# A two-layer vision tower on one core: first softmax packed into 720 columns, embedding chunk by chunk, and new orders of steps

## The chip, the cores and the metric

The kernel runs on one core of one Trainium2 chip. The metric is the device time of one execution in microseconds; lower is better. A core has five engines with a queue of instructions each, which go in the order of the program: TensorE (PE, matmuls), VectorE (DVE), ScalarE (ACT), GpSimd (POOL) and SyncE (SP, which starts the DMAs). They wait for one another through semaphores.

## The reference

16 images of 3 x 96 x 96 become 576 tokens (36 per image) of 256 numbers, and two transformer layers follow.

```python
h = patches(x) @ W.T                                   # (16, 36, 768) @ (768, 256)
h = h + attn0(layernorm(h))      # 16 heads of 16, latent of 64 for k and v, causal softmax, scale 1/sqrt(16)
h = h + int8_linear(layernorm(h), rhs)                 # rows of h and columns of rhs rounded to int8
h = h + attn1(layernorm(h))      # 16 query heads of 64 with rotary positions, one k and v head, causal
h = h + nvfp4_ffn(layernorm(h), gate_w, up_w, down_w)  # 256 -> 1024 -> 256, blocks of 16 rounded to fp4
```

Only floating point values leave the kernel; the output is `h`, 576 x 256 in fp32.

## The kernel before

The 576 tokens are five tiles of up to 128 rows (tile 4 has 64), and for attention four groups of four images, 144 tokens each. Work is cut into named steps such as `xn0.3` (transpose the first normalization of tile 3) or `scores0.1` (first-layer scores of group 1). Four lists written out by hand, `PE_ORDER`, `ACT_ORDER`, `DVE_ORDER` and `POOL_ORDER` (lines 118 to 156), give the order of the steps on each engine; each step waits on semaphores for its inputs. `WARM` says before which steps TensorE runs how many small matmuls on zeroes (warmers, line 883), whose results nobody reads. TensorE writes most results to a ring of four PSUM banks; every result is a job in the order of `PE_ORDER`, and `begin` waits until the job four places earlier has been taken out of its bank.

What the steps of the change do:

- `embed.t` (line 929): six matmuls (K = 768 in chunks of 128) for tile t into a bank of S, or for tile 4 into the ring. `embed.0` waits for the six DMAs of the chunks. ScalarE copies each tile to `h` (line 474, tile 4 through line 456). An fp32 matmul shows in the trace as two passes.
- Normalization of a tile: VectorE's statistics (line 665), three small GpSimd operations (lines 399 to 404), ScalarE's scaling (line 488), TensorE's transpose (line 867).
- `ckv`, `q0`, `k0`, `v0`: latent, queries, keys and values of the first attention for half of the tokens (q and k) or a group (v). The keys are laid out per pair of heads, with zeroes for the other head of the pair, so that 32 rows of queries and 32 x 72 of keys make the scores of two heads.
- `scores0.g` (lines 990 and 997): eight products of an identity with the causal mask fill four banks, and 32 products of 36 query rows by 72 columns add scores. Two images stand side by side in the partitions, from 0 and from 64, so 72 of 128 partitions carry data, and each group takes 4 x 288 = 1152 columns.
- `shift0`, `exp0`, `prob0`: VectorE takes each row's maximum over 36 keys (`mx`, line 687) and subtracts it (line 689), ScalarE takes the exponential (line 526), VectorE sums (694), takes reciprocals (695) and multiplies (696). `pT0` (line 1006) is 16 transposes in four jobs, and `ctx0` the product with v.
- `wmax`, `wmaxT`, `wmaxB`, `wscale`, `wmul`, `wround`, `wadd`, `wT4`: the fp4 rounding of the three weights of the last linear block, in halves (VectorE lines 615 to 647, GpSimd lines 411 and 421). They depend only on the DMAs of the weights and fill gaps. `deq` makes their scales.
- `k1`, `kT1`: keys of the second attention. VectorE multiplies with cosine and sine (lines 679, 681), adds the two parts, written twice, to `k1r` (line 767), and TensorE transposes that (line 1060). `q1` and `qT1` are the same for queries, with GpSimd adding (line 426).
- `gate`, `hidden`, `fp4`, `hidT`, `down`: the last block. From `hidden.0` on it is the tail of the kernel.

## Time and profile before

| | |
|---|---|
| median of the runs | 202.03 us |
| all three runs | 204.22, 202.03, 201.95 us |
| the profiled execution | 203.82 us, span 201.9 us |
| VectorE busy | 153.9 us (76% of the span) |
| TensorE busy | 168.2 us (83%) in 2209 matmul records, of which 20.7 us in 453 warmers |
| ScalarE, GpSimd busy | 91.2 us (45%), 75.5 us (37%) |
| HBM | 9.53 MB read, 0.59 MB written |

The span goes from the first to the last instruction that the profiler recorded; the device time holds what lies around it too. Busy time is the time in which at least one instruction of the engine ran, so it says how full an engine is but not who waits for whom. That stands in the waits, in the chain of work that ended last, and in the timeline. Times of the rows are in us from the start of the span; "mean ns" is the mean length of one instruction of a group.

### The profile page before, as it was taken

What the parts mean: (1) busy time and instruction counts of PE and PEld (TensorE: products, weight loads), DVE (VectorE), ACT (ScalarE), POOL (GpSimd) and SP (SyncE); (2) the same over time, 40 slices, a digit from 0 to 9 for tenths busy, and PEclk for the clock granted to TensorE, in tenths of its full rate; (3) what the DMA queues carried; (4) which work ended last, traced back from release to release, by engine and by line L of the source; (5) the groups of instructions that cost most, each with busy time, mean ns of one, the idle gap of its engine ahead of it and who ended that gap; (6) DMA issues with size and microseconds to landing.
All of it is one profiled execution on the core that took longest, in us unless ns stands there. A gap on an engine that the chain in (4) does not pass through costs nothing.

```text
span 201.9 us, 5298 instructions
## 1 busy us (share of the span) xinstructions
PE 168.2 (83%) x2209; PEld 117.2 (58%) x2209; DVE 153.9 (76%) x328; ACT 91.2 (45%) x210; POOL 75.5 (37%) x98
## 2 busy tenths in 40 slices
PE   7799899789978898999899999897999970095954
PEld 7268656565666645576565867573768550033942
DVE  0013957999999889887896999795747599999971
ACT  2100629679594737455662362349532450035020
POOL 1003234632520644545524466700144314154560
PEclk9999999999999999999999999999699998569978
DMA  4899900023000000000000000000000000000011
GB/s 115 326 422 419 392 10 0 3 65 153 0 3 3 3 0 2 3 0 3 3 0 5 0 3 0 3 5 0 0 3 0 0 3 2 0 0 0 3 69 48
DMA packets 3127, 10.45 MB, mean 52 GB/s; under 512 B 608, under 2 KB 1312, under 8 KB 2464
## 3 DMA queue, kind: packets, MB, share of 16 engines
q1 hardware_dynamic: 2816, 10.12, 13.1%
q8 instruction: 17, 0.28, 0.6%
q14 instruction: 6, 0.05, 0.1%
q10 hardware_dynamic: 288, 0.00, 0.1%
HBM read 9.53 MB, written 0.59 MB: 50 GB/s over the span
## 4 chain that ended last, share of the span: by engine, by line
PE 40%; DVE 38%; POOL 7%; issue 5%; ACT 4%; DMA 4%; SPq 1%; DVEq 0%
PE ring L874 12%; PE ring L894 7%; DMA area_a<-in_emb 4%; PE S L929 4%; DVE w_magic L645 3%; POOL rope L426 2%; DVE mx L687 2%; DVE area_d L689 2%; DVE rsum L694 2%; DVE blk_h L637 2%; DVE blk_w L615 2%; DVE area_b L821 2%; DVE area_d L696 2%; PE ring L1111 2%; PE S L1081 2%
## 5 line engine op out<-in xcount | busy, mean ns | idle before, releaser
L399 POOL TENSOR_SCALAR ve<-mv 128x1 f32<-128x1 f32 x20 | 5.3, 264 | 53.1 <-DVE mv L666 52.7
L883 PE MATMUL ring<-warm_b 128*128 128x72 bf16 x453 | 20.7, 209 | 3.9 <-DVE area_b L821 1.7
L883 PEld LDWEIGHTS ring<-warm_b 128*128 128x128 bf16 x453 | 18.7, 107 | 6.2 <-DVE area_b L821 1.9
L874 PE MATMUL ring<-w_o_s,area_c 128*128 128x256 f32 (+1 forms) x80 | 19.5, 399 | 0.1
L432 POOL TENSOR_TENSOR area_b<-area_b,blk_h 128x1024 f32<-128x1024 f32 (+1 forms) x5 | 9.1, 1821 | 26.2 <-DVE blk_h L634 26.2
L929 PE MATMUL S<-area_a 128*128 128x256 f32 x48 | 16.4, 503 | 1.8 <-DMA area_a<-in_emb 1.7
L456 ACT ACTIVATE area_d<-ring 72x400 f32<-72x400 f32 (+1 forms) x32 | 13.1, 454 | 10.1 <-PE ring L1006 5.6
L488 ACT ACTIVATE xn<-h,neg_mr,rstd 128x256 f32<-128x256 f32 x20 | 11.6, 596 | 13.0 <-POOL neg_mr L404 12.9
L665 DVE BATCH_NORM_STATS2 st<-h 128x6 f32<-128x256 f32 x20 | 8.5, 426 | 11.5 <-ACT h L474 9.4
L874 PEld LDWEIGHTS ring<-w_o_s,area_c 128*128 128x128 f32 (+1 forms) x80 | 14.8, 190 | 3.3 <-issue 0.4
L894 PE MATMUL ring<-w_b_s,xnT 128*128 128x512 f32 (+1 forms) x40 | 16.5, 600 | 0.0
L411 POOL TENSOR_TENSOR wraw<-wraw,blk_w 128x1024 f32<-128x1024 f32 x6 | 11.5, 1933 | 10.4 <-DVE blk_w L717 10.4
L426 POOL TENSOR_TENSOR rope<-rope 128x512 f32<-128x512 f32 x9 | 11.4, 1274 | 10.3 <-DVE rope L681 10.3
L929 PEld LDWEIGHTS S<-area_a 128*128 128x128 f32 x48 | 11.1, 247 | 6.8 <-DMA area_a<-in_emb 5.2
L421 POOL TENSOR_TENSOR wq<-w_magic,blk_w 128x1024 bf16<-128x1024 bf16 x6 | 11.6, 1930 | 7.8 <-DVE w_magic L647 7.8
L438 POOL TENSOR_TENSOR wq<-wq,blk_h 128x1024 bf16<-128x1024 bf16 (+1 forms) x5 | 9.3, 1852 | 8.0 <-DVE wq L647 8.0
L401 POOL TENSOR_TENSOR rstd<-ve,mhalf 128x1 f32<-128x1 f32 x20 | 11.6, 580 | 1.7
L456 ACT ACTIVATE hid_T<-ring 128x1024 bf16<-128x1024 bf16 (+1 forms) x5 | 4.7, 939 | 14.5 <-PE ring L1145 13.9
L867 PE MATMUL ring<-ident_b,xq 128*128 128x128 bf16 (+1 forms) x10 | 1.5, 242 | 11.4 <-DVE xq L804 11.4
L687 DVE TENSOR_REDUCE mx<-S 128x32 f32<-128x1152 f32 (+1 forms) x8 | 8.7, 1088 | 2.2 <-PE S L997 1.2
L696 DVE TENSOR_TENSOR area_d<-area_d,rinv 128x1152 f32<-128x1152 f32 (+1 forms) x8 | 10.0, 1252 | 0.3
L894 PEld LDWEIGHTS ring<-w_b_s,xnT 128*128 128x128 f32 (+1 forms) x40 | 6.3, 179 | 6.7 <-issue 6.6
(170 smaller groups left out, 384.9 us busy)
## 6 DMA issues: line engine op xcount, KB each, us to landing
area_a<-in_emb SPq DMA_DIRECT2D x6, 416.0 KB, 7.3
w_b_s<-in_w_b SPq DMA_DIRECT2D x1, 1152.0 KB, 16.4
wraw<-in_gate_w SPq DMA_DIRECT2D x1, 1024.0 KB, 10.3
wraw<-in_up_w SPq DMA_DIRECT2D x1, 1024.0 KB, 14.0
w_o_s<-in_w_o SPq DMA_DIRECT2D x1, 1024.0 KB, 18.7
wraw<-in_down_w SPq DMA_DIRECT2D x1, 1024.0 KB, 4.8
w_a_s<-in_w_a SPq DMA_DIRECT2D x1, 576.0 KB, 8.5
w_o_rhs_s<-in_w_o_rhs SPq DMA_DIRECT2D x1, 512.0 KB, 12.1
```

Source lines behind the costliest of these rows:

```text
L401: pool.tensor_tensor(rstd[:, i:i + 1], ve[:, i:i + 1], mhalf[:, i:i + 1], ALU.pow).then_inc(pool_step, 1)
L411: pool.tensor_tensor(y, y, blk_w[:, 4, u * 64:(u + 1) * 64].unsqueeze(2).broadcast_to([P, 64, BLK]), ALU.mult).then_inc(wmuled, 1)
L421: pool.tensor_tensor(v, z, blk_w[:, 1, u * 64:(u + 1) * 64].unsqueeze(2).broadcast_to([P, 64, BLK]), ALU.mult).then_inc(wquant, 1)
L426: pool.tensor_tensor(rope[:, 2 * u, :], rope[:, 2 * u, :], rope[:, 2 * u + 1, :], ALU.add).then_inc(rope_sum, 1)
L456: last = act.activation(o, a, f, scale=s)
L488: act.activation(xn[:, i, :], h[:, i, :], ACT.Identity, bias=neg_mr[:, i:i + 1], scale=rstd[:, i:i + 1]).then_inc(xn_ready[n], 1)
L687: yield (dve.tensor_reduce(m_view, s_view, AX.X, ALU.max))
L696: dve.tensor_tensor(p_view, p_view, inv_view.unsqueeze(2).broadcast_to(shape), ALU.mult).then_inc((p_norm0, p_norm1)[layer], 1)
L874: last = pe.matmul(b[0:r, 0:n], lhs(c), rhs_of(c), start=(c == 0), stop=(c == chunks - 1))
L883: pe.matmul(ring[begun[0] % RING][:, 0:72], warm_b[:, :], warm_b[:, 0:72], start=True, stop=True)
L894: last = pe.matmul(b[p0:p0 + r, :], src[:, c, t * P:t * P + r], w[:, c, half * 512:(half + 1) * 512], start=(c == 0), stop=(c == DC - 1))
L929: last = pe.matmul(dst, emb_s[:, k, tok], emb_s[:, k, N:EMB], start=(k == 0), stop=(k == KC - 1))
```

## The change

It has these parts:

1. The lists of all four engines are new, and so is `WARM`: 100 warmers at the start instead of 60, and others moved.
2. `embed.0` now runs over the six chunks and, in each, over tiles 0, 1 and 2. `embed.4` makes two halves of 128 output columns, written to partitions 0 to 63 and 64 to 127 of its bank, and ScalarE takes it out with two copies.
3. The first scores: the first 32 query rows of each image and pair of heads go to one of the four 32-partition quarters (`quadrant`), in 2 x 288 columns. The last four query rows of all pairs go to a fifth block of 72 columns in each of two banks: GpSimd multiplies them with 0/1 masks into `q0L` (step `late0`), and one product per image and chunk makes them. A group now takes 2 x 360 = 720 columns, in two of the four banks of S, so that scores of the next group can be made while those of the last are read. `pT0` is ten transposes in three jobs.
4. `k1r` and line 767 go. TensorE makes the transposed sum: for each of two halves a product of the cosine part and one of the sine part with an identity, added in PSUM.
5. GpSimd sets once to zero the columns from 720 on of `prob`, which the second layer's transposes read; ScalarE makes two more small constants.

```diff
+QM = 32
+QL = SEQ - QM
+BLOCKS = HD0 // 4 + 1
+S0 = BLOCKS * W0
+def quadrant(c, j):
+    return (c + j) % 4
...
-    ("start", 0): 60, ("scores0", 0): 8, ("xn0", 3): 8, ("scores0", 1): 9, ("pT0", 0): 21, ("pT0", 1): 14,
...
+    ("start", 0): 100, ("xn0", 3): 13, ("scores0", 0): 9, ("pT0", 0): 11, ("k0", 1): 8, ("pT0", 1): 12,
...
-    "pT0": lambda g: [("pT0", 4 * g + j, "act") for j in range(4)],
+    "pT0": lambda g: [("pT0", 3 * g + j, "act") for j in range(3)],
+FIRST = 3
...
+            pool.memset(prob[:, :, DC * S0:2 * SLOTS * KS], 0.0).then_inc(pool_init, 1)
...
+                elif step == "late0":
+                    if i == 0:
+                        pool.wait_ge(d_cst, 16)
+                    for c in range(DC):
+                        wait_taken(pool, "q0", 2 * i + c)
+                        q = q0T[:, c, i * HALF:(i + 1) * HALF].rearrange("p (b q) -> p b q", q=SEQ)[:, :, QM:SEQ]
+                        m = cst[:, C_K4 + 4 * c:C_K4 + 4 * c + 4]
+                        pool.tensor_tensor(q0L[:, c, 8 * i:8 * i + 8, :].rearrange("p b (s q) -> p b s q", s=4),
+                                           q.unsqueeze(2).broadcast_to([P, 8, 4, QL]),
+                                           m.unsqueeze(1).unsqueeze(3).broadcast_to([P, 8, 4, QL]), ALU.mult).then_inc(q_late, 1)
...
-                    yield from shift(0, i, S[:, :, 0:8 * SEQ].rearrange("p j (n k) -> p j n k", k=SEQ),
+                    yield from shift(0, i, S[:, 2 * (i % 2):2 * (i % 2) + 2, 0:S0].rearrange("p c (n k) -> p c n k", k=SEQ),
...
-                    wait_taken(dve, "k1", i)
-                    dve.tensor_tensor(k1r[0:r, i % 2, :, :], km[:, 0, :].unsqueeze(1).broadcast_to([r, 2, HD1]),
-                                      km[:, 1, :].unsqueeze(1).broadcast_to([r, 2, HD1]), ALU.add).then_inc(k_rope, 1)
...
                 if step == "embed":
-                    dst = S[:, i, 0:DIM] if i < NT - 1 else begin("tok4", 0)[0:r, 0:DIM]
                     for k in range(KC):
                         if i == 0:
                             pe.wait_ge(d_emb[k], 16)
-                        last = pe.matmul(dst, emb_s[:, k, tok], emb_s[:, k, N:EMB], start=(k == 0), stop=(k == KC - 1))
-                    last.then_inc(pe_tok if i < NT - 1 else made["tok4"], 1)
+                        for t in (range(FIRST) if i == 0 else (i,)):
+                            if t < NT - 1:
+                                last = pe.matmul(S[:, t, 0:DIM], emb_s[:, k, t * P:(t + 1) * P], emb_s[:, k, N:EMB], start=(k == 0), stop=(k == KC - 1))
+                                if k == KC - 1:
+                                    last.then_inc(pe_tok, 1)
+                            else:
+                                b = begin("tok4", 0) if k == 0 else b
+                                for c in range(DC):
+                                    last = pe.matmul(b[c * r:(c + 1) * r, 0:P], emb_s[:, k, tok], emb_s[:, k, N + c * P:N + (c + 1) * P],
+                                                     start=(k == 0), stop=(k == KC - 1))
...
-                    for j in range(4):
-                        for e in (EVEN, ODD):
-                            pe.matmul(S[e:e + 64, j, 0:8 * SEQ], ident_b[0:SEQ, 0:64], cm_b[0:SEQ, 0:8, :], start=True, stop=True)
-                    for s in range(2):
+                    s = 2 * (g % 2)
+                    for c in range(DC):
+                        pe.matmul(S[:, s + c, 0:S0 - W0], sel_m[0:SEQ, :], cm_b[0:SEQ, :, :], start=True, stop=True)
+                    for bb in range(GB):
                         for c in range(DC):
                             for j in range(4):
-                                for e in (EVEN, ODD):
-                                    b = GB * g + 2 * s + e // ODD
-                                    col = (s * DC + c) * W0
-                                    last = pe.matmul(S[e:e + SEQ, j, col:col + W0], q0T[32 * j:32 * j + 32, c, b * SEQ:(b + 1) * SEQ],
+                                b, e = GB * g + bb, 32 * quadrant(c, j)
+                                pe.matmul(S[e:e + QM, s + c, bb * W0:(bb + 1) * W0], q0T[32 * j:32 * j + 32, c, b * SEQ:b * SEQ + QM],
+                                          kbd[32 * j:32 * j + 32, c, b, :, :], start=False, stop=True, skip_group_check=True)
+                    for c in range(DC):
+                        pe.matmul(S[:, s + c, S0 - W0:S0], sel_l[0:SEQ, :], cm_b[0:SEQ, 0:2, :], start=True, stop=True)
+                    pe.wait_ge(q_late, 2 * (g // 2) + 2)
+                    for bb in range(GB):
+                        for c in range(DC):
+                            b, e = GB * g + bb, 32 * bb
+                            last = pe.matmul(S[e:e + 4 * QL, s + c, S0 - W0:S0], q0L[:, c, b, :], kbd[:, c, b, :, :],
+                                             start=False, stop=True, skip_group_check=True)
...
-                    end(pe.transpose(b[:, 0:r], k1r[0:r, i % 2, :, :], ident[0:r, 0:r]), "kT1")
+                    for half in range(2):
+                        for s in range(2):
+                            last = pe.matmul(b[64 * half:64 * half + 64, 0:r], k1m[0:r, i % 2, s, :], ident[0:r, 0:r],
+                                             start=(s == 0), stop=(s == 1))
```

How the order moves, at two places. A row is a line, an operation and what it writes and reads, with x and a count for several alike; lines are those of the kernel that it is taken from. TensorE from its start to the first scores, before (883 warmers, 929 embedding, 867 transposes of the normalized tiles, 933 and 936 the weight maximum, 874 ckv, k0 and q0, 990 and 997 scores0.0):

```order
L883 MATMUL ring<-warm_b 128x72 x60
L929 MATMUL S<-area_a 128x256 x24
L867 MATMUL ring<-cst,xn 128x128 x6
L929 MATMUL ring<-area_a 64x256 x6
L874 MATMUL ring<-xnT,w_a_s 128x288 x2
L933 MATMUL ring<-cst,wmax 1x128 x2
L936 MATMUL ring<-wmax_all,ones 128x1
L874 MATMUL ring<-area_c,w_a_s 128x288 x2
L874 MATMUL ring<-xnT,w_a_s 128x288 x4
L883 MATMUL ring<-warm_b 128x72 x8
L990 MATMUL S<-cm_b,ident_b 64x288 x8
L997 MATMUL S<-area_c 36x72 x32
```

The same stretch now, up to k0 (919 is the warmer, 966 and 972 the embedding, 903 the transpose, 910 the products):

```order
L919 MATMUL ring<-warm_b 128x72 x100
L966 MATMUL S<-area_a 128x256 x24
L972 MATMUL ring<-area_a 64x128 x12
L903 MATMUL ring<-cst,xn 128x128 x2
L978 MATMUL ring<-cst,wmax 1x128
L981 MATMUL ring<-wmax_all,ones 128x1
L903 MATMUL ring<-cst,xn 128x128 x4
L919 MATMUL ring<-warm_b 128x72 x13
L903 MATMUL ring<-cst,xn 128x128 x2
L910 MATMUL ring<-xnT,w_a_s 128x288 x2
L903 MATMUL ring<-cst,xn 128x64 x2
L910 MATMUL ring<-xnT,w_a_s 128x288 x4
```

Tile 4's embedding moved ahead of all transposes, ckv.0 stands behind the transpose of tile 3, and q0 ahead of k0.

VectorE around the first softmax, before (717 the end of wscale.0, 687 and 689 shift0, 645 to 647 wround, 694 to 696 prob0):

```order
L717 TENSOR_SCALAR blk_w<-blk_w,gs 128x128
L687 TENSOR_REDUCE mx<-S 128x32
L689 TENSOR_TENSOR area_d<-S,mx 128x1152
L645 TENSOR_SCALAR w_magic<-wraw 128x1024
L646 TENSOR_SCALAR w_magic<-w_magic 128x1024
L647 TENSOR_SCALAR w_magic<-w_magic 128x1024
L694 TENSOR_REDUCE rsum<-area_d 128x32
L695 RECIPROCAL rinv<-rsum 128x32
L696 TENSOR_TENSOR area_d<-area_d,rinv 128x1152
```

And now (654 and 656 wmax.1, 684 to 686 wround.0, 744 wmaxT.1):

```order
L756 TENSOR_SCALAR blk_w<-blk_w,gs 128x128
L654 TENSOR_REDUCE blk_am<-wraw 128x128
L656 TENSOR_REDUCE wmax<-blk_am 128x1
L684 TENSOR_SCALAR w_magic<-wraw 128x1024
L685 TENSOR_SCALAR w_magic<-w_magic 128x1024
L686 TENSOR_SCALAR w_magic<-w_magic 128x1024
L726 TENSOR_REDUCE mx<-S 128x20
L728 TENSOR_TENSOR area_d<-S,mx 128x720
L744 TENSOR_REDUCE wmax_all<-ring 1x1
L733 TENSOR_REDUCE rsum<-area_d 128x20
L734 RECIPROCAL rinv<-rsum 128x20
L735 TENSOR_TENSOR area_d<-area_d,rinv 128x720
```

wround.0 moved from between shift0.0 and prob0.0 to ahead of both, wmax.1 from ahead of wscale.0 to behind it, and wmaxT.1 into the gap. On GpSimd late0.0 stands between the last st0 and wmul.0. In the tail, hidT.0 moved from between out1.3 and out1.4 to behind xn3.4.

## Rows read from the trace of the kernel before

**Rows 1.** The page's busy tenths, 40 slices of 5 us; PEclk is TensorE's clock.

```profile
DVE  0013957999999889887896999795747599999971
...
PEclk9999999999999999999999999999699998569978
```

**Rows 2.** Windows: length, busy us of each engine (x instructions), then of line 883.

```profile
34.00:139.50 105.50, 95.77 (x1563) 66.42 (x1561) 94.61 (x190) 61.31 (x153) 46.42 (x57) 1.00 0.04 12
...
34.00:139.50 105.50, 8.11 (x185) 6.88 (x183) 1.00 0.04 12
```

**Rows 3.** VectorE's timeline: start us, us, what [idle before it <-releaser].

```profile
34.00 1.36 DVE L687 TENSOR_REDUCE mx<-S 128x32 f32<-128x1152 f32 x1 [1.20 <-PE S L997]
...
138.62 0.83 DVE L696 TENSOR_TENSOR area_d<-area_d,rinv 128x648 f32<-128x648 f32 x1
```

**Rows 4.** Timeline of TensorE and its weight loads at the start.

```profile
0.98 3.78 PE L883 MATMUL ring<-warm_b 128*128 128x72 bf16 x60 [0.98 <-POOL warm_b L390]
...
12.30 10.22 PEld L929 LDWEIGHTS S<-area_a 128*128 128x128 f32 x38 [0.56 <-DMA area_a<-in_emb]
```

**Rows 5.** Timeline of ScalarE: the copies of tiles 0, 1 and 2.

```profile
13.63 0.38 ACT L474 ACTIVATE h<-S 128x256 f32<-128x256 f32 x1 [3.66 <-PE S L929]
17.78 0.38 ACT L474 ACTIVATE h<-S 128x256 f32<-128x256 f32 x1 [3.77 <-PE S L929]
20.37 0.38 ACT L474 ACTIVATE h<-S 128x256 f32<-128x256 f32 x1 [2.21 <-PE S L929]
```

**Rows 6.** The chain that ended last, 20 to 34.5 us: start us, us, what.

```profile
24.34 2.73 PE ring L929 x12
27.07 1.17 PE ring L874 x4
...
33.14 0.83 PE S L997 x53
```

**Rows 7.** TensorE's timeline: the product with v of the second attention, group 0.

```profile
104.62 1.25 PE L1127 MATMUL ring<-area_d,v 36*64 36x288 f32 x16
```

**Rows 8.** Groups by form of GpSimd, 0 to 140 us: count | busy us, mean ns.

```profile
L411 POOL TENSOR_TENSOR wraw<-wraw,blk_w 128x1024 f32<-128x1024 f32 x6 | 11.5, 1933 | 10.4 <-DVE blk_w L717 10.4
```

**Rows 9.** VectorE's timeline: weight rounding, and one rotation of queries.

```profile
36.66 0.68 DVE L645 TENSOR_SCALAR w_magic<-wraw 128x1024 uint16<-128x1024 uint16 x1
37.38 0.43 DVE L646 TENSOR_SCALAR w_magic<-w_magic 128x1024 uint16<-128x1024 uint16 x1
...
108.93 0.69 DVE L679 TENSOR_TENSOR rope<-ring,cst 128x512 f32<-128x512 f32 x1 [1.12 <-PE ring L894]
...
116.78 2.46 DVE L645 TENSOR_SCALAR w_magic<-wraw 128x1024 uint16<-128x1024 uint16 x1
```

**Rows 10.** Groups by form of VectorE and ScalarE, 0 to 140 us.

```profile
L696 DVE TENSOR_TENSOR area_d<-area_d,rinv 128x1152 f32<-128x1152 f32 x4 | 5.6, 1404 | 0.1
L689 DVE TENSOR_TENSOR area_d<-S,mx 128x1152 f32<-128x1152 f32 x4 | 5.4, 1358 | 0.1
L687 DVE TENSOR_REDUCE mx<-S 128x32 f32<-128x1152 f32 x4 | 5.4, 1349 | 1.2 <-PE S L997 1.2
...
L687 DVE TENSOR_REDUCE mx<-S 128x18 f32<-128x648 f32 x4 | 3.3, 828 | 1.0 <-PE S L1081 1.0
...
L695 DVE RECIPROCAL rinv<-rsum 128x32 f32<-128x32 f32 x4 | 1.4, 353 | 0.1
L767 DVE TENSOR_TENSOR k1r<-k1m 128x128 f32<-128x128 f32 x4 | 1.2, 293 | 0.1
L695 DVE RECIPROCAL rinv<-rsum 128x18 f32<-128x18 f32 x4 | 1.1, 266 | 0.1
...
L526 ACT ACTIVATE area_d<-area_d 128x1152 f32<-128x1152 f32 x4 | 4.7, 1168 | 2.4 <-DVE area_d L689 2.4
```

**Rows 11.** TensorE's timeline in the tail, and windows with its granted clock (0.53).

```profile
155.47 0.61 PE L1145 MATMUL ring<-ident_b,wq 128*128 128x128 bf16 x8
...
170.00:181.00 11.00, 4.22 (x22) 1.82 (x24) 10.44 (x20) 1.65 (x4) 4.24 (x2) 0.53 0.00 0
```

149 lines of the change are left out of this document (84 added, 65 removed), and 4 rows, old and new, of the table WARM.

## The prediction

> **What bounds the kernel now.** I read five views, in this order. The busy tenths [rows 1] show VectorE at 8 to 9 tenths in almost every slice from the seventh to the 28th, and hardly busy in the first three (a slice is 5 us). The windows of 34.0 to 139.5 us [rows 2] say it in numbers: of 105.5 us VectorE is busy 94.6, TensorE 95.8, and 8.1 of the latter are warmers, so 87.7 us are work. VectorE is the bound there (its rest is mostly gaps between instructions that wait for one another), and TensorE stands close behind it. This matters below. The stretch begins at 34.0 us, when the first softmax (line 687) stops waiting for scores [rows 3], and ends with the last normalization, 138.62 + 0.83 = 139.45 us [rows 3].
>
> The head, 0 to 34 us, is bound by embedding. The last chunk has landed at 12.3 us [rows 4] and tile 0 leaves PSUM at 13.63, but tile 2 only at 20.37 [rows 5] and tile 4 at 24.34 + 2.73 = 27.07 [rows 6]: the matmuls come tile by tile, each tile needing all six chunks. And they run slowly: 60 warmers end at 4.8 us [rows 4], TensorE then idles between chunks, and tile 1, whose operands are all there, takes 17.78 - 13.63 = 4.15 us, but tile 2, the same twelve passes, 20.37 - 17.78 = 2.59 us, 216 ns a pass [rows 5]. I read this as TensorE at 1.2 GHz until shortly before the end of tile 1 and at 2.4 GHz after it, though the row of the granted clock shows it full from the first slice [rows 1]; a pass at half rate is then 432 ns. From tile 2 on, the chain of waits [rows 6] runs over the block for tile 4 (2.73 us), the products for the latent, q and k (from 27.07 us) and the scores, done at 33.14 + 0.83 = 33.97.
>
> **The head.** 100 warmers instead of 60 take 100 x 3.78/60 = 6.3 us at the pace of [rows 4] and end at 7.3 us at 1.2 GHz, a little earlier if the clock rises meanwhile. Chunk 0 is there by then, and each chunk now has three tiles' work: 3 x 2 passes x 216 ns = 1.3 us at full clock, 2.6 at half. Six chunks are 7.8 us, behind the warmers without a gap, so all three tiles end near 14.9 us instead of tile 2 at 20.37: 5.5 us. With the array never idle, I take the full clock from about 7 us; at half clock for the first two chunks it would be 2.6 us later, and both ends stay in the range.
>
> Tile 3 follows (2.6 us as tile 2), then tile 4 as two 64-column halves of 128 columns. One behind the other they cost the 2.73 us of [rows 6] again; side by side half of it. Line 1127, whose halves use other array columns, runs 16 passes of 288 columns in 1.25 us [rows 7], 78 ns each where 120 would be serial at 2.4 GHz, so I take 1.7 us and keep 1.4 to 2.7. They end near 19.3 us. The Trainium skill, "TensorE: Matmul & The Clock Gate" (Why this matters for your kernels), lets small outputs in different column groups run concurrently, with starts a few ns apart; by it alone the block would cost 1.4 us and the sum come out 0.3 us lower, and the row agrees only in part. Then the same steps as in [rows 6] follow, except that the transposes up to tile 3 stand ahead of ckv.0. VectorE's statistics, GpSimd's three operations and ScalarE's normalization per tile put xn0.3 at about 22 us, and ckv.0, q, k, their eviction and the scores (0.8 + 0.7 us, about as long packed as before) need 7 to 8 us as before (27.07 to 33.97 in [rows 6]): scores near 29.5 to 30.
>
> Two new things queue here. POOL's late0.0 waits for q0 and stands ahead of wmul.0; two products of 128 columns, each by [rows 8] between 128/1024 of 1.93 us and a third of it, together 0.5 to 1.3 us; I take 0.7. It delays wmul.0 until about 27.7, so that is done at 29.6 and VectorE's wround.0, which the new list puts ahead of shift0.0, runs to 31.2. Shift0.0 thus starts at 31.2 rather than 34.0 (2.8 us), with wround.0 (0.68 + 0.43 + 0.43 = 1.5 us, two of its three rows in [rows 9]) behind it instead of ahead and wmaxT.1 (a small maximum, I take 0.3) the other way: 2.8 + 1.5 - 0.3 = 4.0 us. Two more copies on ScalarE near 9 us and a memset on GpSimd lie in idle time; without that cover they cost under 1 us each.
>
> **The packed softmax.** A group had 1152 columns and has 720. Layer 1's 648-column forms give the slope: the maximum takes 1349 ns for 1152 and 828 for 648 [rows 10], 1.034 ns a column, so 902 for 720, 447 ns less. The subtraction (1358), the sum and the product (1404, some of it stalls) go over the same columns at the same rate and lose as much each; the reciprocal goes from 353 for 32 blocks to 278 for 20, by its form with 18 at 266 [rows 10], 75 less. That is 4 x 447 + 75 = 1.86 us a group and 7.5 us for four, all of it on VectorE inside the full stretch. ScalarE's exponential gets shorter too and the evictions of the transposed probabilities go from four to three. TensorE: two plus two mask products instead of eight, 32 scores as before in 32-row tiles and eight more of 16 columns, ten transposes instead of 16; 0 to 1 us less over four groups, taken as nothing. Bounds of the whole part: 5.5 (short forms have a floor) to 8.
>
> **The k rotation.** Line 767 goes: five times 0.29, 1.5 us on VectorE [rows 10]. Its sum is now made by TensorE, four products for one transpose, beside other work.
>
> **The sum.** 4.0 + 7.5 + 1.5 = 13.0 us if all reached the end of the stretch. It won't, for TensorE is next. It idled 105.5 - 95.8 = 9.7 us in the stretch. If these waits stay and all warmers give way, the stretch can shrink to 97.4 us, and its end comes to 31.2 + 97.4 = 128.6 against 139.45: 10.9 us. Prob0.0 loses 0.6 more: only wmaxT.1 (0.3) now stands between shift0.0 and it, where wround.0 stood, and the exponential takes 1168 x 720/1152 = 0.73 us and its hand-overs [rows 10]. So 10.3 us. Ends: 13.0 (no new wait) and 4.0 (all of the two VectorE terms turned into waits); the middle is nearer to the first since I find VectorE late, by about 2 us, at only two places, shift1.2 (scores1.2 now behind out1.0, ffn0.4 and pT1.1) and prob1.2 (exp1.2 behind ctx1.1).
>
> **The tail** after 139.5 us keeps its steps. hidT.0 no longer stands between out1.3 and out1.4 (0.61 us of [rows 11], part of it beside its neighbours), and comes after xn3.4, where it replaces eight warmers and costs 0.2 at most: 0.2 us gained. TensorE is granted 0.53 there from 170 to 181 us [rows 11]; that stays.
>
> In all 10.5 us. The profiled execution took 203.82 us for a span of 201.9, so 193.3. The median of the three runs shown is 202.03, 1.8 lower, with one run at 204.22; part of that is probably when the clock rises in the head, which the longer warming takes out of play, and part may stay. I take 0.3 of it off: 193.0 us.
>
> **The rivals.**
> All comes through (0.15). For: the new lists stagger transposes and products, and TensorE loses some transposes. Against: TensorE's 87.7 us of work. 203.8 - 13.0 - 0.2 = 190.6 us.
>
> The head gives nothing (0.10). ScalarE and GpSimd feed the first scores in list order, and the half clock may stay. Then only 10.3 - 2.8 = 7.5, less 1 for wround.0's wait: 197.1 us.
>
> VectorE's terms become waits (0.07). For: waits for the q product (line 679; one of 1.12 us in [rows 9]) show that TensorE is already late at places. 203.8 - 4.2 = 199.6 us.
>
> The port (0.04). Line 645 takes 0.68 us at 36.66 but 2.46 at 116.78 [rows 9]; GpSimd has products of 1.93 us [rows 8] at such times. The new order sets other pairs beside each other; if all six of line 645 stretched by 1.8 us, five more than now, that adds 9 us: 202.3 us. The Trainium skill, "SBUF — State Buffer" (SBUF: two separate sides), calls the port pair of VectorE and GpSimd an exclusive lock, "not a bandwidth split"; the row agrees with it.
>
> Slower (0.04): the clock falls in the middle. Up to the 28th slice it is full [rows 1]. The new list moves warmers; if TensorE pauses often enough around the first softmaxes and the q transposes, its work there goes at half rate. A pass then takes 432 instead of 216 ns, so T us of full-clock work cost T more, less the slack of TensorE, about 8 us. It makes the kernel slower than now from T = 10.5 + 8 = 18.5 us on; with a third of the 87.7 us of work (29 us) the time is 193 + 29 - 8 = 214 us.
>
> **The numbers.** The forecast has 0.60. Its own range is 190 to 196. The range that holds eight in ten reaches to the first two rivals: 188.5 to 199. A measurement of this kernel tells about 2% from no change, so faster means under 198.0 and slower over 206.1 us. Faster: 0.60 + 0.15 + most of 0.10, 0.84; same: the rest of it, the waits and the port, 0.12; slower: 0.04.
>
> **What would show it.** Right: tile 2's copy near 15 us and the first mx near 31; mx at 0.9 us; no k1r; the last normalization of layer 1 near 129; TensorE with few warmers' worth of idle in the middle; the same tail. Wrong: a tile 2 copy after 17 us (half clock); mx over 1.0 us; waits of VectorE over 4 us more than now in the middle, by whoever ended them; many 2 us forms of line 645's successor; a granted clock under 1.00 before the tail.

## The result, and the profile after

The changed kernel takes 193.95 us (median of 4 runs, 193.72 to 194.07) against 202.0 before; the ratio is 0.961, with a 95% interval of 0.959 to 0.963. Forecast were 193.0 us and a range of 188.5 to 199. Here and below medians are of all executions, while ratios and intervals leave out those more than 1.5% above the fastest of their kernel. The profiled execution took 194.01 us for a span of 192.2; the one before had 203.82 and 201.9, 1.8 us more than its median. The page of the changed kernel, two of its rows, slices of 4.8 us, beside [rows 1]:

```profile
DVE  0007897999988589788988639695858599999991
...
PEclk9999999999999799999999999999999997579999
```

VectorE is no longer at 8 to 9 tenths all through the middle, and the granted clock has a slice of 7 at about 62 us that it did not have. The same windows as in [rows 2], then those of the warmers (line 919), with the columns given there:

```profile
30.90:132.70 101.80, 94.61 (x1571) 65.68 (x1569) 82.60 (x184) 56.17 (x148) 47.39 (x58) 0.98 0.04 13
...
30.90:132.70 101.80, 6.97 (x157) 5.92 (x157) 0.98 0.04 13
```

VectorE is busy 82.60 us of 101.8 where it was 94.6 of 105.5, and TensorE 94.61 where it was 95.8. VectorE lost 12.0 us of work (1.5 of it is wround.0, now ahead of the stretch) and its stretch only 3.7 us. VectorE's timeline has both ends (answering to [rows 3]) and the places where the difference went:

```profile
30.89 0.90 DVE L726 TENSOR_REDUCE mx<-S 128x20 f32<-128x720 f32 x1
...
65.53 0.69 DVE L718 TENSOR_TENSOR rope<-ring,cst 128x512 f32<-128x512 f32 x1 [1.88 <-PE ring L930]
...
112.53 0.83 DVE L726 TENSOR_REDUCE mx<-S 128x18 f32<-128x648 f32 x1 [2.54 <-PE S L1136]
...
115.34 0.83 DVE L733 TENSOR_REDUCE rsum<-area_d 128x18 f32<-128x648 f32 x1 [1.11 <-ACT area_d L606]
...
131.83 0.83 DVE L735 TENSOR_TENSOR area_d<-area_d,rinv 128x648 f32<-128x648 f32 x1
```

So the ledger by the two profiled executions is: head 34.00 - 30.89 = 3.1 us; stretch 105.45 - 101.77 = 3.7 us; tail 62.4 - 59.5 = 2.9 us (from the last normalization to the end of the span). That is 9.7 us.

Where the stretch loses what the packing gives is seen from two more of VectorE's rows, the maximum of group 3 of the first layer and the first maximum of layer 1, before and then after:

```profile
67.72 1.34 DVE L687 TENSOR_REDUCE mx<-S 128x32 f32<-128x1152 f32 x1
91.72 0.83 DVE L687 TENSOR_REDUCE mx<-S 128x18 f32<-128x648 f32 x1 [1.02 <-PE S L1081]
```

```profile
60.28 0.89 DVE L726 TENSOR_REDUCE mx<-S 128x20 f32<-128x720 f32 x1
88.11 0.83 DVE L726 TENSOR_REDUCE mx<-S 128x18 f32<-128x648 f32 x1 [0.68 <-PE S L1136]
```

From the first maximum to that of group 3 it is 29.4 us instead of 33.7, 4.3 us less. By the first maximum of layer 1 it is 57.2 instead of 57.7: only 0.5 us are left, although all four packed softmaxes lie before it. The rest of the 3.7 us, 3.2 us, comes behind it. From 60.3 to 88.1 us TensorE is busy 26.0 of 27.8 us, and 1.6 us of this stretch are a fall of its clock (experiment 9).

The head. TensorE's timeline (as [rows 4]), then ScalarE's copies of tiles 0 to 2 (as [rows 5]):

```profile
0.98 4.64 PE L919 MATMUL ring<-warm_b 128*128 128x72 bf16 x100 [0.98 <-POOL warm_b L408]
7.25 2.91 PE L966 MATMUL S<-area_a 128*128 128x256 f32 x12 [0.26 <-DMA area_a<-in_emb]
11.40 6.74 PE L966 MATMUL S<-area_a 128*128 128x256 f32 x30 [1.24 <-DMA area_a<-in_emb]
18.08 1.53 PE L972 MATMUL ring<-area_a 128*64 128x128 f32 x24
...
14.80 1.18 ACT L508 ACTIVATE h<-S 128x256 f32<-128x256 f32 x3 [4.53 <-PE S L966]
```

All three tiles leave PSUM from 14.80 us on; before the third left at 20.37. TensorE now waits for chunks (0.26 and 1.24 us), so up to there the embedding follows the DMAs. From there the chain that ended last goes on so (start us, us, what):

```profile
24.37 2.15 PE ring L910 x8
...
26.54 0.42 ACT area_c L490
...
27.03 0.40 POOL q0L L433
27.43 1.90 POOL wraw L441
...
29.35 0.70 DVE w_magic L684
```

q, ScalarE's copy, late0.0, wmul.0, wround.0, then the first maximum. The scores are not in this chain: the weight rounding that the new list puts ahead of shift0.0 is what the first softmax waits for. It does so by little: the last product of scores0.0 ends at 30.77 us, the rounding at 30.97.

The packed passes, groups by form of VectorE, 0 to 133 us (as [rows 10]):

```profile
L735 DVE TENSOR_TENSOR area_d<-area_d,rinv 128x720 f32<-128x720 f32 x4 | 3.7, 920 | 0.1
L728 DVE TENSOR_TENSOR area_d<-S,mx 128x720 f32<-128x720 f32 x4 | 3.6, 907 | 0.1
L726 DVE TENSOR_REDUCE mx<-S 128x20 f32<-128x720 f32 x4 | 3.6, 896 | 0.0
L733 DVE TENSOR_REDUCE rsum<-area_d 128x20 f32<-128x720 f32 x4 | 3.6, 895 | 0.6 <-ACT area_d L561 0.6
...
L734 DVE RECIPROCAL rinv<-rsum 128x20 f32<-128x20 f32 x4 | 1.1, 278 | 0.1
```

Each pass costs what the slope of [rows 10] gave (902 and 278 ns).

### The profile page after: what moved, and what is told of

Read it like the earlier page. It is cut to its first block, busy times and chain, and to the rows that moved or that the text cites. A ratio compares the mean times of both kernels' runs of the same rounds, so it can differ in the third digit from the quotient of the medians.

```text
span 192.2 us, 5486 instructions
## 1 busy us (share of the span) xinstructions
PE 160.7 (84%) x2301; PEld 113.6 (59%) x2301; DVE 142.6 (74%) x323; ACT 89.0 (46%) x213; POOL 78.4 (41%) x103
## 4 chain that ended last, share of the span: by engine, by line
PE 43%; DVE 27%; POOL 9%; DMA 6%; ACT 5%; issue 4%; SPq 3%; DVEq 0%
PE ring L910 13%; PE ring L930 9%; DMA wraw<-in_gate_w 6%; POOL wraw L441 3%; PE ring L1166 3%; PE S L1136 3%; DVE area_b L857 3%; DVE blk_h L676 2%; PE ring L1120 2%; POOL wq L451 2%; PE ring L903 2%; DVE wq L685 2%; PE ring L1171 2%; DVE wq L684 2%; ACT area_c L490 2%
## 5 line engine op out<-in xcount | busy, mean ns | idle before, releaser
L919 PE MATMUL ring<-warm_b 128*128 128x72 bf16 x474 | 19.8, 203 | 3.0 <-DVE area_b L857 1.7
L930 PE MATMUL ring<-w_b_s,xnT 128*128 128x512 f32 (+1 forms) x40 | 18.2, 644 | 0.3 <-issue 0.3
L910 PE MATMUL ring<-w_o_s,area_c 128*128 128x256 f32 (+1 forms) x80 | 18.3, 383 | 0.0
L910 PEld LDWEIGHTS ring<-w_o_s,area_c 128*128 128x128 f32 (+1 forms) x80 | 14.0, 179 | 3.0 <-issue 0.3
L490 ACT ACTIVATE area_d<-ring 100x288 f32<-100x288 f32 (+2 forms) x32 | 11.8, 408 | 7.6 <-PE ring L1171 5.1
L966 PE MATMUL S<-area_a 128*128 128x256 f32 x48 | 11.2, 386 | 1.5 <-DMA area_a<-in_emb 1.5
L930 PEld LDWEIGHTS ring<-w_b_s,xnT 128*128 128x128 f32 (+1 forms) x40 | 6.9, 196 | 8.4 <-issue 8.3
L966 PEld LDWEIGHTS S<-area_a 128*128 128x128 f32 x48 | 8.8, 190 | 3.5 <-DMA area_a<-in_emb 2.5
L490 ACT ACTIVATE xqT<-ring 128x256 bf16<-128x256 bf16 (+1 forms) x5 | 1.7, 359 | 19.3 <-PE ring L903 19.3
L490 ACT ACTIVATE area_a<-ring 128x432 f32<-128x432 f32 (+10 forms) x26 | 6.1, 325 | 8.3 <-PE ring L1120 8.2
```

The source lines that it names most:

```text
L490: last = act.activation(o, a, f, scale=s)
L910: last = pe.matmul(b[0:r, 0:n], lhs(c), rhs_of(c), start=(c == 0), stop=(c == chunks - 1))
L919: pe.matmul(ring[begun[0] % RING][:, 0:72], warm_b[:, :], warm_b[:, 0:72], start=True, stop=True)
L930: last = pe.matmul(b[p0:p0 + r, :], src[:, c, t * P:t * P + r], w[:, c, half * 512:(half + 1) * 512], start=(c == 0), stop=(c == DC - 1))
L966: last = pe.matmul(S[:, t, 0:DIM], emb_s[:, k, t * P:(t + 1) * P], emb_s[:, k, N:EMB], start=(k == 0), stop=(k == KC - 1))
```

## The experiments

Times below are medians. The experiments ran on several chips, and the kernel before was timed on each of them beside them (201.7 to 202.3 us). "Reached" gives the start of the first maximum, the end of the last normalization of layer 1 and the span, from the profiled execution; the changed kernel has 30.9, 132.7 and 192.2. One remark is needed to read them: TensorE's granted clock falls to half at some places in some profiled executions and not in others, and the times of one kernel spread by up to 5.6 us (experiment 1), in one case by 6.9 (experiment 7). Each kernel has one profile, so what is read from it holds for that execution.

**1. The changed program with the old lists.**

```diff
-PE_ORDER, ACT_ORDER, DVE_ORDER, POOL_ORDER, WARM of the changed kernel
+those of the kernel before, with
+    embed.0 embed.3 xn0.0 xn0.1 xn0.2 embed.4 ckv.0 ...
+    st0.0 st0.1 st0.2 late0.0 st0.3 st0.4 wmul.0 wmul.1 wadd.0 wadd.1 late0.1 wmul.2 ...
```

> The changed program with the lists and the keep-warm counts of the kernel before (late0.0 put behind st0.2, late0.1 behind wadd.1; embed.0 still covers tiles 0 to 2). If the packed softmax and the embedding carry the gain by themselves: about 197 us (the 1.5 us of the head that do not come from the warmers, some 2.5 us of the middle, and the tail of before). If the gain comes from the lists: 200 to 202. If it is below 195, the lists were worth nothing.

203.27 us (201.13 to 206.72, 10 runs), ratio to before 1.003 (0.998 to 1.007). Reached 33.5, 142.6, 204.9, in the longest of the ten executions. The packing, the dropped k sum and the embedding by chunks, with the old order around them, bring nothing. VectorE has 89.0 us of work between its first maximum and its last normalization (94.6 before), and in the profiled execution the stretch is 3.6 us longer. Part of that is the clock, granted 0.57 in 43 to 47 and 0.66 in 70 to 75 us (and 0.57 in 19 to 27 us of the head), where the kernel before had 1.00. Another part stands in the timeline around the first softmax:

```profile
34.48 0.91 DVE L726 TENSOR_TENSOR area_d<-S,mx 128x720 f32<-128x720 f32 x1
36.64 2.41 DVE L682 TENSOR_SCALAR w_magic<-wraw 128x1024 uint16<-128x1024 uint16 x1 [1.25 <-POOL wraw L439]
...
41.12 1.61 DVE L733 TENSOR_TENSOR area_d<-area_d,rinv 128x720 f32<-128x720 f32 x1
...
47.66 0.17 DVE L745 RECIPROCAL gs<-ring 128x1 f32<-128x1 f32 x1 [1.64 <-PE ring L979]
```

The shorter passes reach wround.0 earlier than GpSimd has finished wmul.0, so VectorE waits (1.25 us), and its passes then fall beside GpSimd's (2.41 us where the same pass takes 0.69 alone, 1.61 where it takes 0.91). So work taken off an engine in a list written for the longer work came back as waits; how much of it did, beside the clock, is not separated. The Trainium skill, "SBUF — State Buffer" (SBUF: two separate sides), calls the port pair of the two engines an exclusive lock; the stretched passes agree with it.

**2. The old program with the new lists.**

```diff
-    embed.0 embed.3 embed.4 xn0.0 wmaxT.0 ...
+    embed.0 embed.1 embed.2 embed.3 embed.4 xn0.0 wmaxT.0 ...
-late0.0, late0.1 in POOL_ORDER
```

The rows show where these lists differ from those of the changed kernel; `WARM` is that of the changed kernel.

> The program before (800 columns over four banks, k1r, tile by tile) with the changed lists and warmers. The 100 warmers should give 2 to 3 us of the head back, but scores0.1 now stands right behind scores0.0 with one set of banks, so TensorE waits there for shift0.0: about 200 us if the head decides, 202 to 205 if that wait does. If it is near 194, the packing was worth nothing.

212.53 us, ratio 1.052 (1.046 to 1.058). Reached 37.3, 147.7, 210.0. (A group has 1152 columns over four banks in this program, not 800.) With four shared banks TensorE waits 2.9 us ahead of scores0.1 for VectorE's subtraction, and VectorE then for it. So program and lists are worth 8 us only together; each alone is worth nothing or costs 10 us. The packed scores, of which two groups fit into the banks, are what the order scores0.0, scores0.1 needs. The clock has a part here too: it was granted 0.51 in 11 to 18, 0.57 in 38 to 46, 0.57 in 62 to 66 and 0.66 in 75 to 80 us, and how much of the 10 us is waits and how much clock is not separated.

TensorE's waits of 30 to 60 us (in total, times, longest), and then one of VectorE's timeline:

```profile
PE S L992 <- DVE area_d L691: 2.9, 1, 2.9
...
42.94 0.28 DVE L707 TENSOR_REDUCE wmax_all<-ring 1x1 f32<-1x128 f32 x1 [2.85 <-PE ring L935]
```

**3. More work on VectorE in the first softmaxes.**

```diff
...
+                if layer == 0:
+                    dve.tensor_reduce(spare[:, 2 * g, :], ones[:, 0:120].unsqueeze(1).broadcast_to([P, 6, 120]), AX.X, ALU.max)
...
+                if layer == 0:
+                    dve.tensor_reduce(spare[:, 2 * g + 1, :], ones[:, 0:120].unsqueeze(1).broadcast_to([P, 6, 120]), AX.X, ALU.max)
```

> The changed kernel with a 720-column reduction more ahead of each first maximum and each first sum (8 of about 0.93 us, 7.4 us of VectorE work, to the old width of the passes and a little more). Theory that TensorE bounds 31 to 133 us: 2 to 4 us slower than the changed kernel, about 197. Rival that VectorE still bounds it: 7 us slower, about 201.

202.0 us (199.36 to 204.1, 10 runs). Reached 31.5, 139.3, 200.4. The eight reductions add 0.8 us each to VectorE's time, 6.5 us, and the last normalization comes 6.6 us later. That speaks for the rival, VectorE as the bound. But where: the last normalization of group 2 is already 4.5 us late (54.14 against 49.67 us) and that of group 3 6.4 us (77.0 against 70.6); behind 77 us nothing is added. And part of it is the clock. A window of this run (columns as above, the seventh number is the granted clock):

```profile
50.00:57.00 7.00, 5.69 (x23) 4.66 (x24) 5.52 (x11) 2.28 (x7) 0.32 (x2) 0.52 0.00 0
```

Half clock around 50 to 57 us was not there in the changed kernel (1.00). How much of the 6.6 us is VectorE's path and how much the clock, this run does not separate.

**4. More work on TensorE between 85 and 112 us.**

```diff
     ("hidT", 4): 20,
+    ("v1", 1): 25, ("q1", 3): 25, ("kT1", 3): 25, ("pT1", 1): 25, ("xn2", 4): 25,
```

> The changed kernel with 25 keep-warm passes more at each of five places between 85 and 112 us (125 of about 42 ns, 5.2 us of TensorE work, nothing else). Theory that TensorE bounds this part: 4 to 5 us slower, about 198.5. Rival that VectorE bounds it: under 2 us slower, below 196.

199.01 us (198.01 to 201.07), 5.1 above the changed kernel. Reached 30.9, 137.0, 198.2. The added passes occupy 4.9 us in the trace, and 4.4 us are lost by the last normalization, at full clock from 77 us on. (The remaining 1.7 us of the longer span are in the tail, where the clock fell at the last transposes, see experiment 8.) Window of 77 to 113 us in the changed kernel and in this one:

```profile
77.00:113.00 36.00, 35.73 (x548) 25.75 (x548) 27.75 (x68) 19.24 (x55) 19.48 (x22) 1.00 0.01 2
```

```profile
77.00:113.00 36.00, 35.73 (x535) 26.60 (x534) 27.26 (x67) 17.29 (x51) 16.95 (x19) 1.00 0.01 3
```

TensorE is busy 35.7 of 36 us with and without the load: it is full, and what is added comes through almost one for one, while VectorE (27.3 to 27.8 us busy) only waits longer (3.34 instead of 2.54 us for scores1.2, 2.03 instead of 1.11 for exp1.2). Between 85 and 112 us, where the passes were put, TensorE is the bound.

**5. 60 warmers at the start.**

```diff
-    ("start", 0): 100,
+    ("start", 0): 60,
```

> The changed kernel with 60 passes ahead of the first chunk, as before, instead of 100. The forecast gave the 100 passes the larger part of 2.8 us in the head: first maximum near 33 us instead of 30.9, time about 196 us. Rival that the chunks decide and not the clock: first maximum under 31.3 us, time within 0.5 us of the changed kernel.

194.49 us (192.81 to 196.87). Reached 32.4, 134.7, 194.2. TensorE's timeline:

```profile
0.98 3.78 PE L919 MATMUL ring<-warm_b 128*128 128x72 bf16 x60 [0.98 <-POOL warm_b L408]
5.26 12.51 PE L966 MATMUL S<-area_a 128*128 128x256 f32 x48 [0.50 <-DMA area_a<-in_emb]
17.70 1.53 PE L972 MATMUL ring<-area_a 128*64 128x128 f32 x24
```

The embedding ends at 19.23 us, with 100 warmers at 19.61. So the 40 warmers gave it nothing: the rival holds for the embedding. The profiled run is 1.5 us late all the same; its clock fell later, at the q and ckv products (granted 0.66 in 22 to 27 us, 1.00 in the changed kernel). The two fastest of the four runs, 192.8 and 192.9 us, are faster than every run of the changed kernel, the other two, 196.1 and 196.9, slower. That the 100 warmers make the time steadier is not excluded.

**6. The embedding tile by tile.**

```diff
-FIRST = 3
+FIRST = 1
-    embed.0 embed.3 embed.4 xn0.0
+    embed.0 embed.1 embed.2 embed.3 embed.4 xn0.0
```

> The changed kernel with tiles 0, 1 and 2 of the embedding computed one after the other again (FIRST = 1, all else as changed). Tile 0 then ends with the last chunk, tile 2 some 2.5 us later (two tiles of six passes pairs at full clock). Theory of the forecast: 1 to 1.5 us slower, about 195. Rival that xn0.x and the statistics hide it: under 0.5 us.

200.03 us (198.17 to 200.39). Reached 35.6, 135.7, 198.0: 4.7 us lost in the head, where 1 to 1.5 was expected. The expectation had tile 2 come 2.5 us after tile 0, half of what two tiles of twelve passes at 216 ns take (5.2 us); it came 5.9 us after it. ScalarE's copies of tiles 0 and 3:

```profile
14.75 0.38 ACT L508 ACTIVATE h<-S 128x256 f32<-128x256 f32 x1 [4.64 <-PE S L966]
...
23.25 0.38 ACT L508 ACTIVATE h<-S 128x256 f32<-128x256 f32 x1 [1.23 <-PE S L966]
```

Tile 0 comes when it did, all others behind it: tile 3 at 23.25 instead of 19.16 us. Computing by chunks puts two more tiles into the time in which the DMAs are awaited, and it keeps TensorE busy there: here it waits 2.18 us for a chunk, and the clock is granted at 0.66 in 12 to 17 us. Against experiment 5 this settles the embedding: the chunks are the gain, in part by the clock, and the warmers are not. The span is 5.8 us longer: 4.7 us of the head, 1.6 less from 60 to 88 us (no fall of the clock at 62 us here) and 2.8 more in the tail, at two falls of the clock (see experiment 8).

**7. The k sum on VectorE again.**

```diff
...
+                    wait_taken(dve, "k1", i)
+                    dve.tensor_tensor(k1r[0:r, i % 2, :, :], km[:, 0, :].unsqueeze(1).broadcast_to([r, 2, HD1]),
+                                      km[:, 1, :].unsqueeze(1).broadcast_to([r, 2, HD1]), ALU.add).then_inc(k_rope, 1)
...
-                    for half in range(2):
-                        for s in range(2):
-                            last = pe.matmul(b[64 * half:64 * half + 64, 0:r], k1m[0:r, i % 2, s, :], ident[0:r, 0:r],
-                                             start=(s == 0), stop=(s == 1))
-                    end(last, "kT1")
+                    end(pe.transpose(b[:, 0:r], k1r[0:r, i % 2, :, :], ident[0:r, 0:r]), "kT1")
```

> The changed kernel with the sum of the rotated keys on VectorE again (k1r, five additions of 0.2 to 0.3 us, 1.5 us with their waits) and one transpose of it on TensorE. If VectorE sets the pace in layer 1: 1.5 us slower, about 195.5. If TensorE does: within 0.4 us, or faster, since four passes a tile become one.

200.51, 200.22, 200.48 and 193.66 us. Reached 30.8, 137.7, 198.7. Neither expectation: three runs lose 6 us, one loses nothing. The mean granted clock was 0.921, 0.929 and 0.921 in the three and 0.964 in the one (0.962 in the changed kernel). The profile is of the first, 200.51 us. Up to the normalization of the softmax of layer 1's first group it is 0.5 us late (94.0 against 93.5 us); then

```profile
94.90 0.29 PE L1137 MATMUL S<-k1T,area_a 64*32 64x36 f32 x13 [0.53 <-issue]
```

TensorE stands for 0.53 us without a wait that the profile shows, and its clock is at half over the next 10 us (TensorE full):

```profile
96.00:106.00 10.00, 10.00 (x54) 5.19 (x53) 4.65 (x9) 4.13 (x11) 1.93 (x1) 0.50 0.01 2
```

The five additions take 3.0 us on VectorE here, 1.8 of it before this place (three take 0.29 us each, two are longer). By the run of 193.66 us and the 0.5 us up to here they cost 0 to 0.5 us by themselves. The last normalization comes 5.0 us late, and the stretch at half clock holds the better part of that. That the additions caused the fall is not shown.

**8. GpSimd's products ahead of the norms.**

```diff
-    ... late0.1 st1.0 wmul.2 wmul.3 st1.1 ...
+    ... late0.1 wmul.2 wmul.3 st1.0 st1.1 ...
```

> The changed kernel with wmul.2 and wmul.3 ahead of st1.0 in the list of GpSimd, where it idles 9.36 us. It takes the 3.8 us of both from in front of the norms st1.1, st1.2 and st2.0, which TensorE waits for just before 61.7 us. Theory that this queue makes the pause in which the clock falls: norms 0.6 us earlier, no fall of the clock at 61.7, 1.5 to 3 us faster, about 191.5. Rival: the fall only moves, or VectorE's passes stretch beside GpSimd at 43 to 47 us (shared port): within 0.5 us, or slower.

194.13 us (193.28 to 195.28), the time of the changed kernel. Reached 30.8, 130.5, 192.8. The two effects cancel. In the changed kernel the chain that ended last runs at 52 to 62 us over GpSimd:

```profile
52.27 3.78 POOL wraw L441 x2
...
60.25 0.61 ACT xn L523
```

and the first q product starts at 61.86 us, at half clock. Window of 60 to 66 us in the changed kernel and, last, here:

```profile
60.00:66.00 6.00, 5.25 (x12) 2.40 (x13) 3.93 (x9) 2.46 (x5) 1.27 (x4) 0.72 0.00 1
```

```profile
60.00:66.00 6.00, 5.19 (x33) 2.76 (x33) 5.23 (x10) 2.84 (x7) 2.33 (x4) 1.00 0.00 0
...
134.00:137.00 3.00, 3.00 (x17) 2.35 (x18) 2.33 (x8) 1.83 (x3) 0.35 (x1) 0.50 0.00 0
```

The last normalization comes 2.1 us earlier and the tail takes 62.3 instead of 59.5 us. The clock falls at two places of the tail where it did not in the changed kernel: from 134 us on, behind pT1.3, and again at the last transposes and products. For the second place the windows here and in the kernel before:

```profile
184.00:188.00 4.00, 3.15 (x36) 2.73 (x37) 2.42 (x5) 1.39 (x2) 1.85 (x2) 0.63 0.29 98
```

```profile
193.00:197.00 4.00, 3.04 (x35) 2.59 (x36) 2.45 (x5) 1.42 (x2) 1.89 (x2) 0.65 0.28 98
```

In the changed kernel the clock is 1.00 in 186 to 190 us. The kernel before had both falls (behind pT1.3 0.66 in 142 to 147 us), and its tail took 62.4 us. Kernels with the second fall alone have tails of 60.5 to 61.2 us (experiments 3, 4, 7, 9, 10 and 11). So the first is worth 1.1 to 1.9 us and the second 1.0 to 1.7.

**9. Warmers into the pause ahead of pT1.3.**

```diff
                 elif step == "pT1":
+                    if i == 3:
+                        pe.wait_ge(s_read1, 3)
+                        for _ in range(24):
+                            pe.matmul(S[:, 0, 0:72], warm_b[:, :], warm_b[:, 0:72], start=True, stop=True)
                     pe.wait_ge(p_norm1, i + 1)
```

> The changed kernel with 24 keep-warm passes (1.0 us) ahead of pT1.3, into a bank of scores that is free, in the pause of 1.02 us in which TensorE waits for silu of gate 0.0 before pT1.3. In the profiled run of the changed kernel the clock stayed full behind this pause, so this run should be the same within 0.5 us, 194, with a smaller spread; where the clock would have fallen there it does not. Rival: the passes delay pT1.3 and with it the tail, 0.5 us slower or more.

193.97 us (193.49 to 195.51). Reached 30.9, 131.6, 192.1. As expected in time; the spread is not smaller. The clock is 1.00 behind pT1.3, but so it was without the 24 passes in the changed kernel and in experiments 3, 4, 5, 7 and 11; that they keep it up is not shown. At the last transposes it fell, and the tail takes 60.5 us for 59.5. More telling is a stretch that the edit does not touch: both kernels start the maximum of group 3 at 60.3 us, and the first of layer 1 at 86.5 here and 88.1 in the changed kernel. The instructions in between are the same; only the clock differs, 1.00 here in the window where the changed kernel had 0.72:

```profile
60.00:66.00 6.00, 5.25 (x29) 2.70 (x30) 5.16 (x11) 2.65 (x6) 1.98 (x5) 1.00 0.00 1
```

One such fall costs 1.6 us, and 1.1 us of it are left at the last normalization.

**10. Both edits together.**

```diff
-    ... late0.1 st1.0 wmul.2 wmul.3 st1.1 ...
+    ... late0.1 wmul.2 wmul.3 st1.0 st1.1 ...
...
+                        for _ in range(24):
+                            pe.matmul(S[:, 0, 0:72], warm_b[:, :], warm_b[:, 0:72], start=True, stop=True)
```

> wmul.2 and wmul.3 ahead of st1.0, and the 24 passes ahead of pT1.3. The run with the first alone reached the last normalization 2.1 us earlier than the changed kernel (130.5 against 132.7 us) and lost 2.7 us behind it, where the clock was at half from 133.8 to 137.3 us. Theory that the pause ahead of pT1.3 lets the clock fall: both together take 2 us off, about 191.5 to 192. Rival that the fall has another origin (only moves): 193.5 to 195.

193.14 us (191.89 to 193.25), ratio 0.959 (0.954 to 0.964). Reached 30.9, 130.5, 191.2. There is no fall behind pT1.3, as in experiment 9; the tail is 60.7 us, for the clock still falls at the last transposes (see experiment 12). The gain of 0.8 us on the changed kernel is less than half of what the theory gave, and no more than the interval allows for chance.

**11. scores1.2 first.**

```diff
-    qT1.3 kT1.3 ffn0.4 pT1.1 scores1.2 xn2.4
+    qT1.3 kT1.3 scores1.2 ffn0.4 pT1.1 xn2.4
-    st3.0 st2.4 shift1.2 prob1.2
+    st3.0 shift1.2 st2.4 prob1.2
-    pT1.1 nm2.4 xn2.4 ctx1.1 exp1.2
+    pT1.1 exp1.2 nm2.4 xn2.4 ctx1.1
```

> The changed kernel with scores1.2 ahead of ffn0.4 and pT1.1 on TensorE, shift1.2 ahead of st2.4 on VectorE, exp1.2 ahead of nm2.4 and ctx1.1 on ScalarE: it takes away VectorE's two largest waits in layer 1 (2.54 us for scores1.2 and 1.11 us for exp1.2). If these waits of VectorE set the pace: up to 3 us faster, about 191. If TensorE sets the pace there, the waits were no cost: within 0.5 us of the changed kernel, or slower by what pT1.1 comes later (up to 1 us).

200.03 us (198.5 to 201.45, 10 runs), 6 us slower. Reached 30.7, 138.7, 199.4. The maximum of group 2 does start 2.0 us earlier, but xn2.4 now comes late, and TensorE stops:

```profile
115.78 0.33 PE L903 MATMUL ring<-cst,xn 64*128 64x64 f32 x2 [2.44 <-ACT xn L523]
...
117.00:123.00 6.00, 6.00 (x31) 4.27 (x24) 2.13 (x4) 1.95 (x5) 5.74 (x5) 0.50 0.01 3
```

A wait of 2.44 us, and then six us at half clock (a timeline row, then a window). xn2.4 is late because st2.4 on VectorE and nm2.4 on ScalarE, which it needs, now stand behind the softmax. The edit did not take VectorE's waits away, only moved them:

```profile
110.55 0.83 DVE L726 TENSOR_REDUCE mx<-S 128x18 f32<-128x648 f32 x1 [2.87 <-PE S L1136]
```

It waits 2.87 us for scores1.2 (2.54 before the edit) and 0.71 for exp1.2 (1.11). So whether these waits cost anything is not answered by this run; what it shows is that a wait of TensorE at this place costs far more than the 2.0 us by which the maximum came earlier.

**12. Warmers through the pause ahead of xn3.3.**

```diff
-    ("xn3", 3): 60,
+    ("xn3", 3): 330,
```

This stands on top of both edits of experiment 10.

> The last version (wmul.2 and wmul.3 ahead of st1.0, 24 passes ahead of pT1.3), and 330 keep-warm passes instead of 60 ahead of xn3.3, to fill 9.5 of the 11.4 us in which TensorE waits there for VectorE's last rounding. In the version without them the clock was at half from 159.5 to 169.8 us, and the turn of tiles 3 and 4, hidT.0 and gate.3 behind the pause took 4.1 us on the chain instead of about 2.1. Theory that a pause of TensorE is what costs: 1.5 to 2 us faster than the version without them, about 191. Rival that VectorE sets the tail in any case (it is 90% busy there): within 0.5 us, 193.

192.1 us (191.41 to 193.42, 6 runs), ratio to before 0.953 (0.948 to 0.958), the fastest median, 1.0 us below experiment 10 where 1.5 to 2 were expected. Reached 30.6, 130.1, 189.7. Window of 152 to 170 us without and with the 270 passes:

```profile
152.00:170.00 18.00, 6.61 (x83) 4.21 (x82) 16.82 (x36) 3.84 (x8) 5.79 (x3) 0.72 0.00 1
```

```profile
152.00:170.00 18.00, 15.16 (x354) 12.89 (x353) 16.79 (x36) 4.25 (x8) 5.80 (x3) 0.91 0.01 3
```

The clock is held through the pause (0.91 for 0.72), and it is worth nothing: from VectorE's last rounding (xq, 165.11 without, 164.73 with) to the end of the next product of up with silu 7.0 us pass in both. Without the passes the chain there runs over gate.3 at half clock, with them over VectorE's rounding of hidden values (a pass of 2.42 us). The rival holds for this place. Normalization to end is 59.6 us against 60.7 all the same, and the chain puts the 1.1 us at the end, where the last transposes and products ran at half clock in the one and at full clock in the other. The windows, without and with:

```profile
183.00:187.00 4.00, 3.69 (x39) 3.22 (x40) 1.87 (x5) 1.62 (x2) 1.31 (x2) 0.57 0.29 98
```

```profile
182.60:186.60 4.00, 3.41 (x48) 2.86 (x48) 2.38 (x6) 1.62 (x2) 1.34 (x2) 1.00 0.29 98
```

Whether the 270 passes keep the clock up there, 20 us later, is not shown; in the changed kernel, which has 60, it was full at that place too. So this version is faster than the kernel before clear of noise, and than the changed kernel by 1.9 us of medians, measured on another chip, with a cause that stays partly open.

## Why the prediction came out as it did

The time was right within 1 us: 193.95 for 193.0. By its steps:

- **Embedding by chunks: right, for one of two reasons, and with luck in the number.** All three tiles were forecast near 14.9 us and came at 14.80. But the forecast tied this to 100 warmers and a full clock from 7 us. They are not what does it: with 60 the embedding ended 0.4 us earlier (experiment 5), and tile by tile with 100 it ended 5.1 us later (23.15 + 1.53 us for 18.08 + 1.53, experiment 6). The sum was also another one: the 100 warmers took 4.64 us for a forecast of 6.3, and the six chunks did not follow without a gap; TensorE waited 0.26 and 1.24 us for DMAs.
- **Tile 4 in halves: right.** 24 passes took 1.53 us, forecast 1.7 and by the Trainium skill's rule 1.4. The Trainium skill, "TensorE: Matmul & The Clock Gate" (Why this matters for your kernels), lets outputs in different column groups run at once; 1.53 us against 2.73 for the undivided block [rows 6] agrees.
- **The first softmax at 31.2 us: right, 30.89.** late0.0's products took 0.40 us each, wmul.0 was done at 29.32 (forecast 29.6), and prob0.0 waited 0.59 for exp0.0 (forecast 0.6). Head: 3.1 us in place of 2.8. The scores ended at 30.77, not at 29.5 to 30; that cost nothing only because the rounding ended 0.2 us later.
- **Packed passes: right.** 896 to 920 ns for 902, 278 for 278. That their price was right said little about their worth: with the old lists it was nothing (experiment 1).
- **k sum: worth small.** Line 767 is gone as forecast (1.5 us of VectorE). Restored, the sum took 3.0 us on VectorE and made 0.5 us at most by itself (experiment 7).
- **TensorE becomes the bound: right for the second part of the stretch, wrong for the first.** Added passes show it for 85 to 112 us (experiment 4), and from 61.9 us on the chain that ended last runs mostly over TensorE. From 31 to 47.6 us the chain still runs nearly all over VectorE, and from 51.0 to 60.2 us over GpSimd; work added to VectorE came through in full up to 77 us, in part by the clock (experiment 3).
- **The stretch of 97.4 us: the step that failed.** It measured 101.8. The step was "if these waits stay and all warmers give way". TensorE's work apart from the warmers is 94.61 - 6.97 = 87.6 us, as forecast (87.7). The waits shrank from 9.7 to 7.2 us, which helps by 2.5. But the warmers did not give way: 7.0 of 8.1 us are still there. 7.0 - 2.5 - 0.1 = 4.4 us, the whole difference. Of this, 1.6 us are the fall of the clock at 62 us (experiment 9), which makes the work look 1.6 us longer. By place, the loss is between group 3's maximum and layer 1's first, where 3.8 of 4.3 us gained are gone again. Whether the warmers in the middle cost what they occupy was not tried.
- **VectorE late at two places: right as to places (shift1.2 waits 2.54 us, prob1.2's sum 1.11), wrong as to "only".** Its largest rope wait, 1.88 us at 65.53, has the clock behind it (0.72 in 60 to 66 us): at full clock, in experiment 9, the same wait is 0.28 us. Whether the two waits cost anything stays open: the edit of experiment 11 moved them and did not remove them.
- **The tail: wrong.** 0.2 us were forecast for hidT.0, 2.9 came. All but 0.1 is the clock, at two places, behind pT1.3 and at the last transposes: where it falls at both, the tail takes 62.3 us with the new order too (experiments 6 and 8). The same instructions behind the same pause of 1.02 us (TensorE waits for silu of gate.0) ran at full clock in the changed kernel's profile and at half in that of experiment 8. So no more than 0.1 us there is shown to be the change's. What makes the profiled execution of before 1.8 us longer than its median is not shown. The forecast put part of it in the head and the falls of the tail are not excluded, but by the mean granted clock it does not come out: of nine later runs of that kernel over 203.6 us six had 0.954 to 0.956, like the profiled one (0.956), and three 0.938 or 0.939, while most of those near 201.5 us had 0.94.

So two errors offset: 3.8 us too much for the middle, 2.7 too little for the tail, both of the profiled executions; the median gained 8.05 us where 9.0 were forecast. That the time came out within 1 us is luck to that extent.

The rival "slower", the clock falling in the middle, had 0.04. It did not decide here, but it was underrated. The forecast's own sign for it, a granted clock under 1.00 before the tail, is there in the changed kernel: 0.98 in the stretch, by the fall at 62 us. Further falls came in experiments 3, 7 and 11, and those kernels were 6 to 8 us slower than the changed one, the falls being a part of it, not the 21 us priced in.

## What to carry to other kernels

Work taken off an engine is worth what the order around it lets through; make the packing and the list together, and measure each without the other before crediting either. Before a list is judged by the waits of the engine that used to be the bound, load each engine by a known amount at the place in question: the one that passes it on is the bound there. An edit that is meant to remove a wait has to be checked for whether it did (experiment 11). On a kernel that keeps TensorE over 90% busy, look at its pauses of 1 to 3 us too and not only at its work; in experiment 11 one cost more than the work it made room for. And compare several profiled executions stage by stage before a gain is credited to an edit: here 2.8 us of a tail were the clock.
